# Accumulated expert rows kept by partition in memory, with four buffers for reading them back

**Profile.** The page is one execution under the profiler, slowest core; times in us unless marked ns, Lnnn a source line. Parts: engine busy times, 40 slices in busy tenths (PEclk is TensorE's granted clock), DMA queues, the critical chain, the costliest instruction groups (busy, mean ns, idle before and its releaser), DMA issues. The chain is left out here.

```text
span 5305.1 us, 72474 instructions
## 1 busy us (share of the span) xinstructions
PE 4422.0 (83%) x21774; PEld 1678.8 (32%) x21775; DVE 3041.7 (57%) x5454; ACT 2105.6 (40%) x3845; POOL 1822.3 (34%) x1328
## 2 busy tenths in 40 slices
PE   5499999994699999999999999966999999565323
PEld 2133333332422222222222222223444444344222
DVE  4777777774687776767676677634000000567562
ACT  3311111114626665656565566653443344413100
POOL 1000000003727776767676777771000000303001
PEclk9799999996969999999999999987999999866655
DMA  1343344434722222322222222010000000213204
GB/s 68 73 101 88 88 103 95 90 69 159 257 37 30 32 32 30 41 31 30 31 36 31 37 31 32 7 48 35 0 0 0 0 0 0 99 44 124 78 0 138
DMA packets 208215, 295.49 MB, mean 56 GB/s; under 512 B 43943, under 2 KB 136109, under 8 KB 206525
## 3 DMA queue, kind: packets, MB, share of 16 engines
q1 hardware_dynamic: 179768, 256.87, 21.9%
q10 hardware_dynamic: 23808, 25.17, 1.3%
q0 software_dynamic: 4368, 10.07, 0.6%
HBM read 94.49 MB, written 69.73 MB: 31 GB/s over the span
## 5 line engine op out<-in xcount | busy, mean ns | idle before, releaser
L1578 DVE TENSOR_REDUCE at_mx<-at_side 128x1 f32<-128x512 f32 x2048 | 1295.0, 684 | 415.1 <-PE at_side L1481 404.2
L1652 ACT ACTIVATE at_P<-at_S 128x512 f32<-128x512 f32 x2048 | 1120.2, 599 | 749.5 <-PE at_S L1513 698.1
L1411 POOL TENSOR_TENSOR at_pairs<-at_P 128x2048 f32<-128x2048 f32 x256 | 1160.3, 4533 | 316.1 <-ACT at_P L1652 295.5
L1513 PE MATMUL at_S<-at_qo,at_ko 99*128 99x512 bf16 x2048 | 784.2, 387 | 76.0 <-ACT at_P L1652 76.0
L1481 PE MATMUL at_side<-at_ko,at_qo 96*128 96x512 bf16 x2048 | 788.8, 398 | 44.0 <-DMA at_ko<-qk 23.3
L1929 ACT ACTIVATE ff_hs<-ff_ph,ff_b 128x512 f32<-128x512 f32 x512 | 351.6, 687 | 524.0 <-PE ff_ph L1899 524.0
L1524 PE MATMUL at_num<-at_P,at_rvt 128*32 128x512 f32 x4096 | 550.1, 609 | 0.0
L1899 PE MATMUL ff_ph<-ffn_Y,ff_w 128*128 (+1 forms) x1024 | 524.3, 594 | 8.7 <-DMA ff_b<-in_b_dram 8.7
L1913 PE MATMUL ff_po<-ff_hs,ff_w2s 128*128 128x512 f32 x1024 | 522.5, 592 | 0.0
L616 PE MATMUL la_acc<-la_rep,la_wagg 128*32 128x512 f32 x4096 | 511.1, 606 | 1.2 <-DMA la_rep<-la_pad 1.2
L773 DVE SCALAR_TENSOR_TENSOR la_dwq<-la_pad,la_taps,la_dwq 128x1024 f32<-128x1024 f32 x384 | 491.7, 1280 | 7.2
(11 more groups left out here) (409 smaller groups left out, 4601.0 us busy)
## 6 DMA issues: line engine op xcount, KB each, us to landing
la_rep<-la_pad SPq DMA_DIRECT2D x512, 162.2 KB, 3.6
qk<-ap_part SPq DMA_DIRECT2D x32, 768.0 KB, 3.7
at_qo<-qk SPq DMA_DIRECT2D x192, 128.0 KB, 4.6
at_ko<-qk SPq DMA_DIRECT2D x192, 128.0 KB, 7.7
n_ln_xs<-X SPq DMA_DIRECT2D x96, 256.0 KB, 2.3
u<-ap_us SPq DMA_DIRECT2D x32, 320.0 KB, 4.0
X<-in_x_dram SPq DMA_DIRECT2D x4, 2048.0 KB, 22.1
proj<-la_y POOLq DMA_DIRECT2D x32, 256.0 KB, 2.3
```

Of the source, the lines that this page charges most:

```text
L1411: g.tensor_tensor(pairs[i % 2][:, :, :], P[a][:, :, :], P[a + 1][:, :, :], ALU.add).then_inc(pair_done, 1)
L1513: pe.matmul(S[n % RING][:, :], ko[u][:, h, j * C:(j + 1) * C], qo[u][:, h, half * CH:(half + 1) * CH], start=True, stop=True).then_inc(s_r ...
L1578: v.reduce_max(mx[:, n // 2, n % 2:n % 2 + 1], side[bank][:, :], AX.X).then_inc(side_saved, 1)
L1652: a.activation(P[k % SLOTS][:, i, :], S[(4 * k + i) % RING][:, :], ACT.Exp).then_inc(p_ready, 1)
```

**Timings so far.**

| what | before |
|---|---|
| median of 3 runs | 5307.86 us (5302.34 to 5311.43) |
| the profiled execution: its time, its span | 5307.08 us, 5305.1 us |
| busy share of the span: PE, DVE, ACT, POOL | 83%, 57%, 40%, 34% |
| last scatter-add issued (POOL at work) | 5235.4 us |
| first read of `res` issued | 5238.7 us |
| one read of `res` from issue to landing: least, median, most | 3.8, 4.6, 7.6 us |
| one store of an image from issue to landing: least, median, most | 2.7, 4.9, 7.0 us |
| the operation that makes `ids` (L2444, DVE) | 0.167 us, at 5184.4 us |

**Reference program.**

```
routed  = xf[idx]                       # 8 experts, 128 tokens each, chosen by a Sinkhorn routing
outputs = einsum('hmei,eio->hmeo', routed, experts) * gate_values
s = zeros((N, o_dim)).at[idx_flat].add(outputs)
c = zeros((N,)).at[idx_flat].add(1.0)
out = s / (c + 1.0)[:, None]
t = t + out;  x = from_tokens(t)        # back to (16, 128, 32, 32)
```

**Change tried.** Row t of `res` is no longer token t: token 128 * tile + p lies in row 128 * p + tile. So a partition's 128 rows lie together, and an image takes eight neighbouring rows (4 KB) from each. The gather from `tokens` keeps `ids`; the scatter gets a second list, `places`. The zeros are written in the new order. There are four buffers for reading back, and SyncE's and TensorE's loops go over four images at a time.

```diff
 # phase_route, sync: the zeros
-                    sp.dma_start(D["res"][k * 16 * C:(k + 1) * 16 * C, :].rearrange("(t p) c -> p t c", p=C),
+                    sp.dma_start(D["res"].rearrange("(p t) c -> p t c", p=C)[:, 16 * k:16 * k + 16, :],
                                  zeros[:, :, :]).then_inc(zero_out, 16)
...
 # phase_route, vector
                 step(v.scalar_tensor_tensor(ids[:, :], tile_of[:, :], float(C), tok[:, :], ALU.mult, ALU.add))
+                step(v.scalar_tensor_tensor(places[:, :], tok[:, :], float(NT), tile_of[:, :], ALU.mult, ALU.add))
...
 # phase_experts
-        rows = [m.sb(f"rows{u}", [C, TI, C]) for u in range(2)]
+        rows = [m.sb(f"rows{u}", [C, TI, C]) for u in range(4)]
...
-        rows_in = [m.sem("rows_in0"), m.sem("rows_in1")]
+        rows_in = [m.sem(f"rows_in{u}") for u in range(4)]
...
-                    g.indirect_dma_start(D["res"], bass.IndirectOffsetOnAxis(ap=ids[:, e:e + 1], axis=0), give[:, e, :], None,
+                    g.indirect_dma_start(D["res"], bass.IndirectOffsetOnAxis(ap=places[:, e:e + 1], axis=0), give[:, e, :], None,
                                          compute_op=ALU.add).then_inc(added, 16)
...
-                    wait_if(sp, x_mm, 2 * b - 2)
-                    sp.dma_start(rows[u][:, :, :], D["res"][bass.ds(b * N, N), :].rearrange("(t p) c -> p t c", p=C))\
+                    wait_if(sp, x_mm, 2 * b - 6)
+                    sp.dma_start(rows[u][:, :, :], D["res"].rearrange("(p t) c -> p t c", p=C)[:, bass.ds(b * TI, TI), :])\
                       .then_inc(rows_in[u], 16)
-                over(sp, B, step)
+                over(sp, B, step, 4)
...
-                    pe.wait_ge(rows_in[u], 8 * (b - u) + 16)
+                    pe.wait_ge(rows_in[u], 4 * (b - u) + 16)
...
-                            done = pe.transpose(px[u][h][:, r, :], rows[u][:, 4 * h + r, :], K["ident"][:, :])
+                            done = pe.transpose(px[u % 2][h][:, r, :], rows[u][:, 4 * h + r, :], K["ident"][:, :])
...
-                over(pe, B, step)
+                over(pe, B, step, 4)
```

More of the change, by code:

```diff
@@ L2169, with phase_route @@
 CLIP = 1e-10
-def phase_route(nc, K, D, Y, ids, ws):
+def phase_route(nc, K, D, Y, ids, places, ws):
     with Mem(nc, "sk") as m:
@@ L2449, in _, with phase_experts @@
                 step(v.reduce_sum(ws[:, :], sel[:, :, :], AX.X))
-def phase_experts(nc, K, D, X, ids, ws):
+def phase_experts(nc, K, D, X, ids, places, ws):
     TI = N // C
@@ L2580, in build @@
             Y = m.sb("Y", [C, T])
-            ids, ws = m.sb("ids", [C, E8], mybir.dt.int32), m.sb("ws", [C, E8])
+            ids, places = (m.sb(x, [C, E8], mybir.dt.int32) for x in ("ids", "places"))
+            ws = m.sb("ws", [C, E8])
             phase_norm(nc, K, X, Y, "n4", D["tokens"])
-            phase_route(nc, K, D, Y, ids, ws)
-            phase_experts(nc, K, D, X, ids, ws)
+            phase_route(nc, K, D, Y, ids, places, ws)
+            phase_experts(nc, K, D, X, ids, places, ws)
 def layout(inputs):
```

**Effect.** The edit hardly moved the run time (-0.31%).

The change made the kernel 0.3% faster: 5291.75 us median of 8 runs (5288.95 to 5299.31) against 5309.82 us (8 runs, 5302.34 to 5314.57). The ratio is 0.9969, with a 95% interval of 0.9959 to 0.9979. The forecast was 5289 us, in a range of 5281 to 5299.

What follows compares the result with a forecast made beforehand. The prediction took the last stage as bound by DMA work after the change: 21.8 + 20.5 us plus about 4 us, 46 to 47 instead of 66.4. From 5307.9 - 19.5 + 0.2 it got about 5289 us, range 5281 to 5299.

Steps and rivals of the forecast that it cites:

- A chain of read and transposes holds the stage: Last stage before the change, 66.4 us: waits alternate one 512 KB read (3.78 us or more) with eight transposes of 1.98 us.
- The DMA engines' work then becomes the limit: Last stage after: four buffers keep the queue filled, so about 42.3 us of DMA work, above 31.7 us of transposes, limits.
- The reads cost 29.3 us as 512 B packets and 21.8 us as 4 KB packets: Last stage's reads: 29.3 us with 16,640 packets of 512 B; 21.8 us with 4 KB, taken from the input's load.
- The sum: Last stage after: reads 21.8 us plus stores 20.5 us, with about 4 us of ends, gives 46 to 47 us.
- ends: Last stage: the first read's latency and the last store, about 4 us added to the DMA engines' work.
- Pieces 64 KB apart could double the reads' cost: Last stage's reads: doubled to 58.6 us, stage 83 us, kernel slower at about 5325 us; slower had chance 0.04.
- The other parts cost little: Outside the last stage: second list 0.17 us more, zeroing already in 8 KB pieces, eight scatter-adds still 128 single rows each.

**Why the prediction was right in the time and wrong in one of its reasons.**

The forecast was 5289 us, in a range of 5281 to 5299, and the kernel took 5291.8. **The main cause** of the gain is the four buffers for reading the accumulated rows back, in place of two. With them alone, and the old order of the rows, the kernel took 5293.9 us against 5309.5 before (ratio 0.9971, 0.9962 to 0.9981); the whole change had 0.9969 (0.9959 to 0.9979). With the new order alone, and two buffers, it took 5311.9 us (ratio 1.0007, 0.9997 to 1.0016): no gain. The last stage reads the rows back image by image, transposes them, adds them to `X` and stores the result. Its lengths give the four corners:

| the last stage, us | two buffers | four buffers |
|---|---|---|
| 512 B packets | 66.4 | 49.1 |
| 4 KB packets | 64.4 | 46.5 |

With four buffers the loops of SyncE and TensorE also go over four images at a time, which was not tested apart; but all that the chain of waits before puts on SyncE's loop steps and on issuing is 2.0 us of the 66.4, so that can't be the cause of 17.3. What held the reads back with two buffers is SyncE's wait for the transposes. In the last stage before it was (waiter and line, what for, us in total, times, longest us):

```profile
SPq L2492 <- PE ex_px L2515: 42.9, 14, 4.6
```

- **"A chain of read and transposes holds the stage": right.** With two buffers a read is issued only when an older one has been transposed, so reads and 2 us transposes alternate and the rate drops between them: 253 GB/s on the mean. The prediction saw each image nearly in series; the chain has one read and one set of transposes per pair of images, 42.7 us of reads and 17.4 of transposes in all. Larger packets left that chain as it was (261 GB/s). Two more buffers broke it, with either packet (342 and 361 GB/s).
- **"The DMA engines' work then becomes the limit": right.** In the changed kernel the engines were busy 43.3 of the 46.5 us, and over 30 us of them they moved 414 GB/s (the fullest slice had 433). Eight buffers in place of four took 1.3 us off the stage; leaving out half of the stores took 7.3 us off.
- **"The reads cost 29.3 us as 512 B packets and 21.8 us as 4 KB packets": the step that failed.** The 29.3 us were the share of time for which packets of the reads occupied the engines, taken as work. That share depends on what else is under way. For the same 8.39 MB it came to 33.7 us with larger packets and two buffers, 28.1 us (57.3% of 49.1) with small packets and four, and 22.7 us (48.9% of 46.5) with both. The price is read better from slices in which the engines do nothing but read: 347 GB/s with 512 B packets, about 402 (the mean of 402, 398, 426 and 381) with 4 KB. For 8.39 MB that is 24.2 and 20.9 us. So the packets are worth about 3 us where the engines are full; the stage was 2.6 us shorter for them with four buffers (and 2.0 with two). I had put 7.5 us on them. The kernel's times don't resolve this: the ratios' intervals with four buffers overlap almost entirely, and the stage's lengths are of one profile each.
- **The sum came out because the wrong term belonged to the time before.** The forecast took the time before from the profile (66.4 us) and the time after from a floor (21.8 + 20.5 + 4 us of ends = 46 to 47); the reads measured 22.7, the stores 20.6 and the ends 3.2 us, and the stage 46.5. That 0.9 us too little on the reads met 0.8 us too much on the ends is luck. The 29.3 us were never part of that sum, only of its explanation. With the small packets, 29.3 + 20.5 + 4 would have been 53.8 us, and the chip took 49.1; with the 24.2 us it is 48.7. The forecast also counted from 5307.9 us, the median known then; against 5309.8 the change saved 18.1 us, and the stage's 19.9 differ from that by less than executions of one kernel do.
- **"Pieces 64 KB apart could double the reads' cost": they didn't.** Each read takes 128 pieces of 4 KB that lie 64 KB apart, and the first full slices ran at 381 to 426 GB/s, like the load of the input, whose pieces lie side by side (385 to 431 GB/s in its last 15 full slices of 1 us).
- **The other parts cost little, as said.** From the first zeros issued to the first scatter-add it took 282.0 us with the change, and without the new order 279.1 us before and 281.9 with four buffers alone, in two executions of the same code; the eight scatter-adds were spread over 28.6 us before and 28.5 after.

The Trainium skill, "DMA: Bandwidth & Descriptors", section "Specifications", gives 512 B as the least transfer for line rate. This case agrees only in part: 512 B packets ran at 347 GB/s where 4 KB ones had about 402. The same page, section "Where 436 GB/s comes from", has about 358 GB/s of HBM as what binds between HBM and on-chip memory, and beside it a measured 425 GB/s for 16 MB. Here the measurement differs from the first figure and lies near the second: the changed kernel moved 414 GB/s over 30 us of reads and stores, as the last two columns show (stretch, its length, busy time of PE, PEld, DVE, ACT and POOL, granted TensorE clock, DMA share, GB/s; PEld is TensorE's loading of weights, and the DMA share comes out just over 1):

```profile
5256.00:5286.00 30.00, 18.14 (x89) 14.66 (x88) 14.95 (x24) 0.00 (x0) 0.00 (x0) 0.70 1.02 414
```

**What to carry to other kernels.**

When transfers and compute alternate in the chain of waits, count first how many transfers are in flight and what holds the next issue back. Holes in the rate's slices were the sign here that depth was missing, and packet size then bought no time (ratio 1.0007). Take a transfer's price from slices in which the engines are full, as bytes over GB/s, not from the share of time that its packets occupied. Once the slices were full without holes, leaving out stores helped (7.3 us), and more buffers mostly lengthened the latency (7.8 to 12.3 us).

**What was unexpected of the hardware.**

Larger packets raised the time for which packets occupied the engines, from 29.3 to 33.7 us, when two reads were in flight, and lowered it, from 28.1 to 22.7 us, when four were. No run shows why. And the transposes got faster without being touched. The granted TensorE clock over the stage, in the same columns as above, before and with four buffers alone:

```profile
5238.70:5305.10 66.40, 30.54 (x128) 25.28 (x128) 21.96 (x32) 0.00 (x0) 0.00 (x0) 0.53 0.75 253
```

```profile
5247.90:5297.00 49.10, 22.59 (x128) 19.52 (x128) 20.84 (x32) 0.00 (x0) 0.00 (x0) 0.71 0.99 342
```

When transposes came closer together, up to 24 in a row instead of 16, the mean clock rose from 0.53 to 0.71 of 2.4 GHz (0.50 is its lower level of 1.2 GHz), and 128 of them took 22.6 us of TensorE instead of 30.5. What this gave in time isn't shown. With two buffers a faster clock could have counted, for the transposes are 17.4 us of the chain there; with four, the DMA engines are full and TensorE isn't the limit.
